# Attention output of a gated cross-attention block: operands of the softmax-times-v product swapped

## What was changed

The softmax exponentials become the stationary operand (128 rows, 64 columns: one batch entry's queries), and v moves, 25 columns for two heads. The output then has the tokens on its partitions, 64 for each of the two batch entries of the pair, and two products stand beside each other. The copy to `oT` and the four transposes of each pair are gone; the reciprocals wait for the product itself. The number of matmuls of the product stays.

```diff
@@ attend
-                for k in range(TPR // 2):
-                    for b in range(2):
-                        for j in range(4):
-                            tt, u = 2 * k + j // 2, j % 2
-                            t = 2 * (TPR * r + tt) + u
-                            col = (TPR // 2 * r + k) * P + b * SEQ
-                            last = mm(o_ps[32 * j:32 * j + 32, col:col + SEQ],
-                                      vz[:, s.ring(2), t, b, :, :].rearrange("p a c -> p (a c)"),
-                                      p32[:, r, u, tt * P + b * SEQ:tt * P + (b + 1) * SEQ], start=True, stop=True)
+                width = VW + HD + 1
+                for tt in range(TPR):
+                    for u in range(2):
+                        t = 2 * (TPR * r + tt) + u
+                        for b in range(2):
+                            last = mm(o_ps[SEQ * b:SEQ * (b + 1), 2 * VW * t:2 * VW * t + width],
+                                      p32[:, r, u, tt * P + b * SEQ:tt * P + (b + 1) * SEQ],
+                                      vz[:, s.ring(2), t, b, :, :].rearrange("p a c -> p (a c)")[:, 0:width], start=True, stop=True)
                 last.then_inc(S["pv_done"], 1)
-
-            def out_transposes(s):
-
-                pe.wait_ge(S["oT_done"], s.done())
-                for k in range(4):
-                    cols = slice(k * P, (k + 1) * P)
-                    last = nc.tensor.transpose(o_ps[:, cols], oT[:, cols], ident32[:, :])
-                last.then_inc(S["o_done"], 1)
...
@@ ScalarE
-            def take_oT(s):
-
-                act.wait_ge(S["pv_done"], s.done(0, ROUNDS))
-                nc.scalar.activation(oT[:, :], o_ps[:, :], ACT.Copy).then_inc(S["oT_done"], 1)
...
@@ VectorE, inverses
-                dve.wait_ge(S["o_done"], s.done())
+                dve.wait_ge(S["pv_done"], s.done(0, ROUNDS))
```

More of the change, by code:

```diff
@@ L209, in flamingo_block @@
         p32 = sb("p32", [P, ROUNDS, 2, 512])
-        oT = sb("oT", [P, 512])
         asum = sb("asum", [P, DIM])
@@ L268, in flamingo_block @@
             sq_done ss_done half_ms_done seeded newton nt1 nt2 nt3 norm_done hi_q hi_k lo_q lo_k qT_done0 qT_done1 kT_done0 kT_done1
-            v_taken s_done p_done pv_done oT_done o_done rinv_done attn_done x1_done bn2 mv2_done ve2_done rstd2_done yn_done
+            v_taken s_done p_done pv_done rinv_done attn_done x1_done bn2 mv2_done ve2_done rstd2_done yn_done
             y_tr yT_hi_done yT_lo_done up_done tanh_done gt_done h_done h_hi_done h_lo_done
@@ L560, in fill @@
                 transposes(at(4))
-                out_transposes(at(0))
                 scores(at(1), 0)
@@ L569, in fill @@
                 y_transposes(at(0))
-                out_transposes(at(1))
                 scores(at(2), 0)
@@ L577, in fill @@
                 y_transposes(at(1))
-                out_transposes(at(2))
                 project(at(5), "v")
@@ L585, in fill @@
                 y_transposes(at(2))
-                out_transposes(at(3))
                 scores(at(4), 0)
@@ L594, in fill @@
                 transposes(at(7))
-                out_transposes(at(4))
                 ffn_piece(at(5), 0)
@@ L611, in emit @@
                 ffn_piece(s.back(2), 0)
-                run(out_transposes, s.back(3))
                 run(transposes, s)
@@ L737, in fill @@
                 k_high(at(2))
-                take_oT(at(0))
                 take_v(at(2))
@@ L742, in fill @@
                 exps(at(1), 1)
-                take_oT(at(1))
                 squares(at(4))
@@ L751, in fill @@
                 split_weights(5)
-                take_oT(at(2))
                 take_v(at(4))
@@ L759, in fill @@
                 t_hi(at(6))
-                take_oT(at(3))
                 y_hi(at(2))
@@ L766, in fill @@
                 exps(at(4), 1)
-                take_oT(at(4))
                 y_hi(at(3))
@@ L784, in emit @@
                 run(squares, s.back(1))
-                run(take_oT, s.back(3))
                 run(y_hi, s.back(4))
```

## The computation

```python
# x, ctx: (64, 64, 256); 32 heads of 8; hidden size 1024; float32
q = rmsnorm(heads(layernorm(x) @ Wq.T)); k = rmsnorm(heads(ctx @ Wk.T)); v = heads(ctx @ Wv.T)
attn = softmax(q @ k.T * 8 ** -0.5)
x = x + tanh(g_xattn) * merge(attn @ v)
n = layernorm(x)
x = x + tanh(g_ffn) * ((silu(n @ Wgate.T) * (n @ Wup.T)) @ Wdown.T)
```

## Where the time went without the edit

| | |
|---|---|
| time, median of 3 runs | 501.89 us (501.14 to 502.23) |
| the profiled execution: time, span | 502.29 us, 500.4 us |
| mean granted TensorE clock | 0.979 of full speed |
| TensorE matmul busy | 463.1 us (93%) |
| TensorE weight load busy | 396.0 us (79%) |
| VectorE, ScalarE, GpSimd busy | 345.7, 265.9, 308.0 us |
| chain that ended last, share of TensorE | 73% |

### Its profile

How to read it: one execution, slowest core, us unless ns; L and a number is a source line. 1 busy time by engine, 2 the same in 40 slices (tenths; PEclk the granted TensorE clock), 3 DMA queues, 4 the chain that set the end, 5 groups by cost and what they waited for, 6 DMA issues and landing times.

```text
span 500.4 us, 13852 instructions
## 1 busy us (share of the span) xinstructions
PE 463.1 (93%) x5504; PEld 396.0 (79%) x5504; DVE 345.7 (69%) x784; ACT 265.9 (53%) x586; POOL 308.0 (62%) x647
## 2 busy tenths in 40 slices
PE   2576778998999999999999999999999999999997
PEld 1465665777988898889988898889988898769887
DVE  5757867778578857787678867787678867754441
ACT  3546756656366635664466635765466635651340
POOL 1687775777567755777567755777567755732340
PEclk9869889999999999999999999999999999999999
DMA  6287866244474446335464446335463345320101
GB/s 189 85 149 129 147 116 150 54 85 88 85 127 86 71 64 114 74 64 86 85 127 85 79 56 114 78 62 86 85 128 65 64 57 89 59 32 1 43 0 43
DMA packets 117136, 42.58 MB, mean 85 GB/s; under 512 B 102992, under 2 KB 116304, under 8 KB 117072
## 3 DMA queue, kind: packets, MB, share of 16 engines
q1 hardware_dynamic: 112800, 37.50, 42.6%
q10 hardware_dynamic: 4272, 4.20, 2.6%
HBM read 12.32 MB, written 4.19 MB: 33 GB/s over the span
## 4 chain that ended last, share of the span: by engine, by line
PE 73%; POOL 7%; DVE 6%; DMA 5%; issue 3%; SPq 2%; ACT 2%; POOLq 0%; DVEq 0%; ACTq 0%
PE bank L402 21%; PE bank L404 19%; PE bank L403 19%; PE bank L474 5%; PE bank L459 4%; PE bank L484 2%; DMA kT<-kz 2%; PE bank L492 2%; POOL nt L1150 2%; DMA xbuf<-x 1%; POOL rqk L1157 1%; SPq L331 1%; POOL nt L1152 1%; POOL nt L1154 1%; PE bank L416 1%
## 5 line engine op out<-in xcount | busy, mean ns | idle before, releaser
L1172 POOL TENSOR_TENSOR h_lo<-hb,h_hi 128x512 fp32r<-128x512 f32 x64 | 83.3, 1302 | 54.1 <-ACT h_hi L696 53.5
L402 PE MATMUL bank<-yT_hi,wup_hi 128*128 128x512 f32 x256 | 105.2, 411 | 0.5 <-DVE hb L937 0.4
L403 PE MATMUL bank<-yT_lo,wup_hi 128*128 128x512 f32 x256 | 101.2, 395 | 0.0
L404 PE MATMUL bank<-yT_hi,wup_lo 128*128 128x512 f32 x256 | 101.1, 395 | 0.0
L402 PE MATMUL bank<-wdn_hi,h_hi 128*128 128x256 f32 x256 | 74.2, 290 | 0.1
L636 ACT ACTIVATE p<-bank 128x512 f32<-128x512 f32 x128 | 69.2, 596 | 7.9 <-PE bank L459 7.8
L404 PE MATMUL bank<-wdn_hi,h_lo 128*128 128x256 f32 x256 | 72.0, 281 | 0.0
L403 PE MATMUL bank<-wdn_lo,h_hi 128*128 128x256 f32 x256 | 71.9, 281 | 0.0
L1163 POOL TENSOR_TENSOR kz<-qk,kz 128x256 f16<-128x256 f32 x58 | 43.9, 776 | 44.0 <-ACT kz L675 44.0
L402 PE MATMUL bank<-wqkv_hi,tT_hi 128*128 128x256 f32 x192 | 60.0, 313 | 10.6 <-DVE tT_lo L838 5.9
L696 ACT ACTIVATE h_hi<-hb 128x512 fp32r<-128x512 f32 x64 | 40.3, 629 | 54.2 <-DVE hb L942 54.2
(11 more groups left out here) (73 smaller groups left out, 950.1 us busy)
## 6 DMA issues: line engine op xcount, KB each, us to landing
xbuf<-x SPq DMA_DIRECT2D x32, 128.0 KB, 3.3
cbuf<-ctx_in SPq DMA_DIRECT2D x32, 128.0 KB, 2.5
out<-obuf ACTq DMA_DIRECT2D x7, 512.0 KB, 3.8
stage<-w_up SPq DMA_DIRECT2D x4, 512.0 KB, 5.1
stage<-w_down SPq DMA_DIRECT2D x2, 512.0 KB, 4.5
kT<-kz SPq DMA_TRANSPOSE x58, 4.5
stage<-w_qkv SPq DMA_DIRECT2D x2, 384.0 KB, 4.3
out<-obuf ACTq DMA_DIRECT2D x4, 128.0 KB, 1.7
```

Source lines behind the costliest of these rows:

```text
L402: mm(o, lh, rh, start=first, stop=False)
L403: mm(o, lh, rl, start=False, stop=False)
L404: return mm(o, ll, rh, start=False, stop=last)
L1172: g.tensor_tensor(h_lo[:, c, :], hb[:, c % 3, :], h_hi[:, c, :].bitcast(F32), ALU.subtract).then_inc(S["h_lo_done"], 1)
```

## On the chip

The edit cost 3.3% of the run time.

| | before | after |
|---|---|---|
| time, median | 501.6 us (501.14 to 502.23, 4 runs) | 518.57 us (515.54 to 519.54, 4 runs) |
| ratio, 95% interval | | 1.0327 (1.0309 to 1.0346) |
| profiled execution: time, span | 502.29, 500.4 us | 519.54, 517.7 us |
| mean granted TensorE clock | 0.979 | 0.960 |
| TensorE matmul busy | 463.1 us | 486.7 us |

The account below looks back on a forecast made before the run. The prediction took TensorE's own time to bound the loop: 0.80 us longer product less 0.43 us of transposes, 0.37 us a pair, gave +9.3 us, plus 1 us in the fill, on 501.6 us: 512 us, range 503.5 to 518.

Parts of the forecast that it names:

- TensorE sets the pace in the loop, so its own time is what counts.: In the loop: TensorE, busy 56.00 of 56.00 us, sets the pace; the copy freed on ScalarE brings almost nothing.
- The load of 64 columns, put at 50 to 54 ns, becomes the pace, 0.40 us more per call.: In the product: 16 unhidden weight loads per column group make a call about 0.98 us, 0.80 us more per pair.
- The transposes give back 0.43 us a pair.: On TensorE in the loop: removing the four transposes saves 0.43 us per pair.
- 0.37 us a pair, in 25 pairs, +9.3 us.: In the loop: 0.80 minus 0.43 us makes pairs slower, in some 25 of 32 pairs with TensorE full.
- In the fill the shorter chain and the longer product about cancel, +1 us.: In the fill: the chain without copy (0.6 us) and transposes nearly offsets the longer product, leaving +1 us.
- If the load were quicker, the transposes' time would be won in all pairs, about 488 us.: Rival for the product: 18 ns loads keep calls at 0.58 us or less, winning 13.8 us; chance of faster 0.20.

## Looking back

### Why the forecast had the right sign and too small a size

The main cause of the measured 17 us: with the softmax weights stationary, a call of the product loads 64 columns at a time instead of 32, in 16 turns of two side by side instead of 8 turns of four, and the load, no longer hidden behind the stream of 25 columns, sets the pace. A call rose from 0.58 to 1.05 us, 0.94 us a pair, against 0.40 us that the removed transposes gave back. With only 32 of the 64 columns loaded (and so half of the output computed), a call took 0.63 us and the kernel 499.69 us; with all queries, but 32 columns at a time in four column groups, 0.68 us and 502.36 us.

- *TensorE sets the pace in the loop, so its own time is what counts.* Right for the way the time went: TensorE stayed busy 56.00 of 56.00 us. What the copy freed on ScalarE brought was not measured by itself.
- *The load of 64 columns, put at 50 to 54 ns, becomes the pace, 0.40 us more per call.* Right in mechanism, short in size: two loads follow each other every 58 ns, so 16 turns take 0.93 us, a call takes 1.05 us instead of 0.98, and the rise is 0.47 us. The Trainium skill (TensorE: Matmul & The Clock Gate, section "LDWEIGHTS") states that a load takes about columns / 1.2 ns, whatever the rows: 53 ns for 64 columns, an estimate. The trace agrees to within 5 ns.
- *The transposes give back 0.43 us a pair.* Nearly: with them put back in the changed kernel two calls stood 14.93 instead of 14.53 us apart, so 0.40 us.
- *0.37 us a pair, in 25 pairs, +9.3 us.* Mis-sized by the terms above: a pair grew by 0.94 - 0.40 = 0.54 us (14.53 against 13.99), and from the sixth pair's first call to the last call the loop grew by 12.47 us.
- *In the fill the shorter chain and the longer product about cancel, +1 us.* This step failed most: the fill, up to the first call of the sixth pair, grew by 4.86 us. With the old product, copy and transposes in the first five pairs, and all else as changed, the kernel took 512.9 us instead of 518.57. The shorter chain had nothing to set against the product: with only copy and transposes left out the fill ended at 80.76 us, against 80.52 before. With the new product and the transposes kept it ended at 83.35 us, 2.8 us later than before, and with the whole change at 85.38 us. These are single profiles, and runs of one kernel differ by 2 to 4 us. Part of the rise may be the clock. From 25 to 50 us the granted clock was 0.57 instead of 0.78 (the lower of its two levels, 1.2 GHz, for much of that stretch), and there TensorE was busy 20.88 us instead of 17.32. How much is the clock and how much the longer calls is not separated: the kernel with the new product and the transposes had 0.977 in its profile, and of the four runs of the change the one at 0.977 took 515.54 us, the three at 0.960 to 0.964 took 518.3 us or more. The three other kernels without copy and transposes in any pair also had a lower clock (medians 0.969 to 0.973) than the kernel before (0.983), so that leaving these out of the fill may itself cost clock; no run shows why.
- *If the load were quicker, the transposes' time would be won in all pairs, about 488 us.* The condition did not occur, and its price was wrong as well. With the old product and only copy and transposes left out, the kernel took 499.51 us, 1.8 us less than before. Some pairs lasted 13.61 us instead of 13.99, but in others TensorE waited for a ring of GpSimd, VectorE and ScalarE work, of which one turn took 14.14 us, and the pair took 14.15 us. So, although TensorE was busy all the time in the windows table before, most of the 0.40 us a pair could not be won; over the loop it came to 2.89 us, 0.11 us a pair.

The forecast was 512 us with 503.5 to 518 as range; 518.57 us lies just outside. Of the miss of 6.6 us about 3 are the loop's and about 4 the fill's.

### What to carry to other kernels

Before operands are swapped, price the weight load (its time for the stationary columns, times the turns of a column group) as well as the stream, since here the longer of the two set the pace: 25 moving columns saved nothing, and 64 stationary ones cost 58 ns a turn. If the swap is wanted all the same, try the 64 stationary columns in two halves of 32, so that all four column groups load at once: that alone took a call from 1.05 to 0.68 us, and brought the kernel back to the time of before (502.36 us), not below it. An engine that is full does not show how near the next bound lies, so a saving needs a second look at the next ring of waits: the same transposes were worth 0.11 us a pair with the old product and 0.40 us with the new one, where TensorE alone set the pace.

### What the runs showed of the hardware

- Loads for different column groups start together (four by 20 ns after the first) and take their columns at the same time: the same 128 columns, 64 for each of two batch entries, took 58 ns as two loads of 64 and 35 ns on average as four loads of 32 (0.75 us less about 0.19 us for one matmul of that line, over the 15.75 steps of a call).
- With four loads of 32 side by side, instructions of the product started every 9 ns on average (64 in 0.56 us), and within one column group every 35 ns on average. The Trainium skill (TensorE: Matmul & The Clock Gate, section "Back-to-back issue gap") gives an issue floor of about 25 ns for up to 64 moving columns. The starts within one group stay above it; for starts across groups the measured 9 ns are well below, and the measurement decides.
- The mean granted clock differed between kernels with the same product: 0.960 with the whole change, 0.977 with copy and transposes put back (one profile each). The rows by stretch show the clock of the changed kernel below full speed in the fill (0.57 from 25 to 50 us) and at 1.00 in the loop (217 to 273 us).
